# The root of the output norm spread over the channels by two fp32r products per chunk, in place of one in fp32

## The edit

`rr` is still taken by the power, then rounded to fp32r (`rrh`), and the remainder `rr - rrh` is kept as `rrl`, both by POOL. `spread` multiplies each with the identity, in fp32r, into the same columns of the bank. A copy of the identity in fp32r is made once by VectorE at the start. On POOL the root of head d moves ahead of the scaled masks of level 4 and 8.

```diff
+        rrh = sb("rrh", [P, NC], F32R)
+        rrl = sb("rrl", [P, NC], F32R)
+        idr = sb("idr", [P, P], F32R)
...
                 now(pe, u, "rr_ok")
                 for c in range(NC):
-                    last = mm(bS[:, c * P:(c + 1) * P], rr[:, c:c + 1].to_broadcast([P, P]), const(K_ID, P),
-                              start=True, stop=True)
+                    cols = bS[:, c * P:(c + 1) * P]
+                    mm(cols, rrh[:, c:c + 1].to_broadcast([P, P]), idr[:, :], start=True, stop=False)
+                    last = mm(cols, rrl[:, c:c + 1].to_broadcast([P, P]), idr[:, :], start=False, stop=True)
                 last.then_inc(S["rb_mm"], 1)
...
             now(pe, gu, "xT_ok")
+            pe.wait_ge(S["idr_ok"], 1)
...
                 now(ve, u, "st_mm")
-                before(ve, u, "rr_ok")
+                before(ve, u, "rr_raw")
...
             last.then_inc(S["zeros_ok"], 1)
+            constant_wait(ve)
+            nc.vector.tensor_copy(idr[:, :], const(K_ID, P)).then_inc(S["idr_ok"], 1)
             layer_norm(gu)
...
-                GT(rr[:, :], st[:, :], const(K_NHALF, NC), ALU.pow).then_inc(S["rr_ok"], 1)
+                GT(rr[:, :], st[:, :], const(K_NHALF, NC), ALU.pow).then_inc(S["rr_raw"], 1)
+                now(gp, u, "rr_raw")
+                nc.gpsimd.tensor_copy(rrh[:, :], rr[:, :]).then_inc(S["rr_hi"], 1)
+                now(gp, u, "rr_hi")
+                GT(rrl[:, :], rr[:, :], rrh[:, :].bitcast(F32), ALU.subtract).then_inc(S["rr_ok"], 1)
...
                 up(a, 2)
-                scaled_masks(a, 1)
                 if d:
                     scales(d)
+                scaled_masks(a, 1)
                 spare(a.h, 2)
```

More of the change, by code:

```diff
@@ L214, in build @@
             "POOL": ["wf_lo", "wh_lo", "g_sum", "os_ok", "kl2", "kl4", "kl8", "kl16", "kl32", "kl64", "kl128", "nh_ok",
-                     "mb0", "mb1", "mb2", "wo_ok", "rr_ok"],
+                     "mb0", "mb1", "mb2", "wo_ok", "rr_raw", "rr_hi", "rr_ok"],
         }
@@ L232, in build @@
                 "wsum_ok", "wsum_mm", "scales_ok", "decay_ok", "zeros_ok",
-                "below_ok", "ternary_ok", "sum_0",
+                "below_ok", "ternary_ok", "sum_0", "idr_ok",
                 "ffn_mm", "ffn_gate", "ffn_u", "ffn_hid", "hid_hi", "hid_lo"]
```

## The program it belongs to

```python
o = scan of the delta rule                      # per token and head, 128 channels
g2 = (hidden_states @ Wga @ Wgb)
normed = o * rsqrt(mean(o * o, -1) + EPS) * norm_w
o = normed * sigmoid(g2)
return o @ Wo                                   # summed over the 16 heads
```

## Baseline

| what | before |
|---|---|
| time, median of 3 runs | 508.08 us (507.4 to 510.11) |
| span of the profiled execution, slowest core (1) | 506.7 us |
| spans of the 8 cores | 502.3 to 506.7 us |
| TensorE (PE) busy | 456.4 us, 90% |
| VectorE (DVE) busy | 399.2 us, 79% |
| ScalarE (ACT) busy | 337.3 us, 67% |
| POOL busy | 334.0 us, 66% |
| groups at `spread`, L565 | 128 records, 19.2 us busy |
| `scales`, L1500 | 16 operations, 16.2 us busy |

### Its profile

The page is one execution under the profiler, slowest core; times in us unless marked ns, Lnnn a source line. Parts: engine busy times, 40 slices in busy tenths (PEclk is TensorE's granted clock), DMA queues, the critical chain, the costliest instruction groups (busy, mean ns, idle before and its releaser), DMA issues. The chain is left out here.

```text
span 506.7 us, 22609 instructions; the slowest of 8 cores (502.3 to 506.7 us)
## 1 busy us (share of the span) xinstructions
PE 456.4 (90%) x9298; PEld 351.4 (69%) x9298; DVE 399.2 (79%) x921; ACT 337.3 (67%) x701; POOL 334.0 (66%) x470
## 2 busy tenths in 40 slices
PE   1968689899999999999999999999999999999995
PEld 1556578677777676767676767676767676777773
DVE  5988884898898988898989898989898989743212
ACT  2464575587878787878787878787878786425130
POOL 2057586678787868687878787878787876642101
PEclk9978799899999999999999999999999999999996
DMA  8910000101010101010100101010101000000001
GB/s 242 327 51 7 1 2 1 39 8 40 8 39 8 41 8 39 9 41 11 38 19 32 36 13 39 8 39 10 39 8 41 8 4 10 3 8 1 3 2 43
DMA packets 6437, 16.83 MB, mean 33 GB/s; under 512 B 960, under 2 KB 3136, under 8 KB 5824
## 3 DMA queue, kind: packets, MB, share of 16 engines
q1 hardware_dynamic: 6336, 15.39, 9.9%
HBM read 14.86 MB, written 0.52 MB: 30 GB/s over the span
## 5 line engine op out<-in xcount | busy, mean ns | idle before, releaser
L1461 POOL TENSOR_TENSOR G<-G 128x256 f32<-128x256 f32 (+2 forms) x96 | 74.8, 779 | 65.3 <-PE bank L439 41.3
L1114 DVE SCALAR_TENSOR_TENSOR acc<-bank,smalls,acc 128x510 f32<-128x510 f32 x144 | 106.6, 740 | 7.5 <-ACT acc L804 5.6
L1150 DVE TENSOR_TENSOR KQ<-KQ,G 128x512 f32<-128x512 f32 (+1 forms) x112 | 75.1, 670 | 19.6 <-PE bank L448 9.8
L1469 POOL TENSOR_TENSOR KL<-KL,G 128x256 f32<-128x256 f32 x96 | 63.8, 665 | 8.4 <-PE bank L448 7.7
L439 PE MATMUL bank<-KQ,KL 128*64 128x64 f32 x1280 | 56.0, 230 | 12.2 <-POOL KL L1469 11.1
L872 ACT ACTIVATE M<-bank 128x256 f32<-128x256 f32 x80 | 30.2, 378 | 49.7 <-PE bank L470 43.6
L439 PEld LDWEIGHTS bank<-KQ,KL 128*64 128x64 f32 x1280 | 45.3, 139 | 22.7 <-issue 20.6
L371 PE MATMUL bank<-xh,whi 128*128 128x512 f32 x96 | 48.1, 501 | 2.5 <-POOL wlo L1505 1.6
L1492 POOL TENSOR_TENSOR mb<-cst,b2n 128x128 f32<-128x128 f32 x96 | 42.8, 465 | 10.6 <-DVE b2n L1137 10.6
L804 ACT ACTIVATE acc<-bank,smalls 128x512 f32<-128x512 f32 x48 | 33.0, 687 | 25.1 <-PE bank L373 24.6
L1505 POOL TENSOR_TENSOR wlo<-wraw,whi 128x128 fp32r<-128x128 f32 (+1 forms) x64 | 42.9, 691 | 7.5 <-ACT whi L943 7.5
(11 more groups left out here) (159 smaller groups left out, 1189.1 us busy)
## 6 DMA issues: line engine op xcount, KB each, us to landing
wraw<-wh_dram SPq DMA_DIRECT2D x16, 448.0 KB, 3.3
wo<-wo_dram SPq DMA_DIRECT2D x1, 2048.0 KB, 19.6
slots<-wup_dram SPq DMA_DIRECT2D x1, 1024.0 KB, 9.9
slots<-wgt_dram SPq DMA_DIRECT2D x1, 1024.0 KB, 12.7
slots<-wdn_dram SPq DMA_DIRECT2D x1, 1024.0 KB, 15.0
wgb<-wgb_dram SPq DMA_DIRECT2D x16, 64.0 KB, 1.9
xt<-x_dram SPq DMA_DIRECT2D x1, 512.0 KB, 3.6
out_dram<-xt SPq DMA_DIRECT2D x2, 256.0 KB, 2.2
```

Of the source, the lines that this page charges most:

```text
L1114: STT(a, s, smalls[:, u.h, c0 + 3 - j:c0 + 4 - j], a, ALU.mult, ALU.add).then_inc(S[f"cv{j}_{n}"], 1)
L1150: TT2(o, o, g, ALU.mult).then_inc(S[f"kq{2 * h}"], 1)
L1461: GT(G[2 * h][:, :].unsqueeze(2), g2[:, :, 0, :], g2[:, :, 1, :], ALU.mult)
L1469: GT(o, s, g, ALU.mult).then_inc(S[f"kl{2 * h}"], 1)
```

## Measured

About level: a run takes 0.36% more time than it did.

| what | before | after |
|---|---|---|
| time, median of 13 runs each | 507.4 us | 509.4 us |
| ratio after to before | | 1.0036, 95% interval 1.0019 to 1.0052 |
| time forecast | | 508.7 us, 504 to 515 |
| span of the profiled execution, slowest core | 506.7 us | 507.0 us |
| PE busy, POOL busy | 456.4, 334.0 us | 455.4, 342.2 us |

The kernel is slower by 0.36%, 1.8 us by the ratio. The loss is small, so it has to be looked for stage by stage and on every core; the spans of the two slowest cores, 506.7 and 507.0 us, don't show it.

A forecast was written before the change was run, and what follows sets the result against it. The prediction took TensorE, 90% busy, to set the order, so the pace of the spread's eight products counts. It summed 508.1 + 0.5 in the tail + 0.1 for the products = 508.7 us, range 504 to 515.

The forecast's parts named there:

- The fp32r products save nothing: Spread in each head: weight loads set 0.11 to 0.12 us per product; between 0 and +1 us over 16 heads.
- fp32r streams 128 columns at 0.22 us each: Spread products: 0.22 us instead of 0.11, adding 0.88 us per head, 522 us in all; chance of slower 0.3.
- fp32r weights load faster: Spread products: weights load in half the time, saving 0.4 us per head, 502 us in all; chance of faster 0.2.
- POOL in the steps costs nothing: Steady heads: two more POOL operations, 0.4 to 0.5 us with waits, swallowed by 1.56 us of POOL idle time.
- The copy of the identity at the start: Kernel start: the copy lies in the start's wait for other results; no time added to the sum.
- The tail, +0.5 us: Last head: its products wait for the longer root on POOL with nothing to hide it, +0.5 us.
- The forecast sum of +0.6 us: Whole kernel: +0.5 us in the tail and +0.1 us for the products.
- its base, 508.1 us: Whole kernel: the starting time, 508.1 us, to which the forecast added its terms.
- same: Whole kernel: the outcome of about unchanged time, chance 0.5, beside faster 0.2 and slower 0.3.

## Looking back

### Why the prediction was nearly right, and what it missed

**The fp32r products save nothing: right.** The change spreads the root by eight fp32r products per head instead of four fp32 products, which leave two records each. The prediction held that the load of 128 columns of weights, not the columns that stream, sets how fast the products follow. Eight fp32r products start 0.11 us apart at full clock, as the eight records of the four fp32 products did. Products of 16 columns go at 0.11 us as well. Two rivals, that fp32r streams 128 columns at 0.22 us each and that fp32r weights load faster, both fell by the same number. Only the first distance is longer, 0.17 us, so that a head's eight products take 0.95 us in place of 0.91; that isn't seen in the length of the steps. The Trainium skill, page "TensorE: Matmul & The Clock Gate", section "LDWEIGHTS (loading the stationary operand)", gives a weight load as its columns divided by 1.2, in ns, which makes an estimate of 107 ns for 128 columns. The distance in the trace at full clock, 0.11 us, agrees; at half clock it is 0.21 us, and there the measurement decides.

**POOL in the steps costs nothing: right.** The prediction let the two new POOL operations, which split the root (the power -0.5) into two parts, vanish in POOL's idle time. The copy and the subtraction take 0.19 and 0.20 us, and with their waits the products can start 0.53 us later after the root; the root itself was moved ahead of the mask product, so the parts were there 0.6 us before TensorE came to them in a steady step. POOL's idle time further on in the step shrank from 1.56 to 0.84 us. Most steps last 24.68 to 24.71 us before and after. With the last head alone put back to the old way, and the whole change left in the 15 others, the kernel took 507.88 us beside 507.8 (ratio 1.0005, 0.9984 to 1.0025). The copy of the identity at the start was put at nothing too, and the first head's sums start at 116.0 us after and 116.2 before.

**The tail, +0.5 us: the mechanism right, the size too small.** The sum had half a microsecond for the last head's products waiting on the longer root. The wait was right to 0.03 us: root to first product 1.60 us in place of 1.07. What the term left out is what the wait did to TensorE's clock. The trace of the kernel before showed that the clock can fall there: on its slowest core the eight records of the last head's spread took 1.81 us, against 1.16 us in a step, at a granted clock that went from 1.00 to 0.50. The tail leaves TensorE empty several times, 1.16 us before the sums, 0.33 us before the spread, 0.78 us behind it; the change made the second of these 0.86 us. In the profiled execution of the kernel before two of eight cores fell from 2.4 to 1.2 GHz in this stretch, in that of the kernel after all eight did. On a core that falls early the output products last 3.78 us instead of 1.99, and from the last sums to the first addition of the output it is 7.2 us. At full clock it is 4.93 us without the two operations and 5.46 us with them.

**The main cause of the outcome is this tail: two operations on 128 by 4 elements in the last head's chain, 0.5 to 0.6 us by themselves and some 1 us through the granted clock.** Those two operations alone, put into the last head of the kernel before with all products left in fp32, gave 510.23 us beside 507.8 (ratio 1.004, 1.0019 to 1.0061), which is the whole loss. With TensorE's gaps in the tail filled by products that nobody reads, no core fell in the profiled executions, and the changed kernel took 507.84 us, the ratio to the unfilled kernel before 0.9997; the kernel before, filled in the same way, took 506.9 us. The mean span of a core then differs by 0.61 us between the two (503.08 and 503.69), in place of 1.70 (503.67 and 505.37). The same holds within one series of runs: with the two operations alone the mean span was 505.31 us, 1.64 more than before. That the clock stayed up where the gaps were filled agrees with the Trainium skill, page "TensorE: Matmul & The Clock Gate", section "What's actually happening": the throttled state is the default, and activity lifts it.

The forecast sum of +0.6 us was a third of the measured 1.8 us. That the forecast time, 508.7 us, lies only 0.7 us below the measured 509.4 is in part luck: its base, 508.1 us from 3 runs, was 0.7 us above the median of 13 runs, 507.4, and this made up for half of the 1.4 us by which the sum fell short of the difference of the medians, 2.0 us. The range, 504 to 515 us, and "same" as the likeliest case held, but a range of 11 us says little about a change of 1.8.

**What stays open.** How often a core falls in a given kernel. With the two POOL operations alone, one of eight cores fell in the profiled execution, with the whole change all eight, yet the two kernels have the same mean span and the same mean clock over their runs. A profile is one draw; the share of some 1 us rests on the means over the runs and on the filled pair. Nor is it known which of the tail's gaps decides. In the changed kernel the clock fell 1.9 to 2.4 us after the start of the last sums on five cores, about while the products still waited for the root (they start at 2.35 us), and at 3.1 to 5.1 us on three; on the two cores of the kernel before that fell it was 2.1 and 2.3 us, when the products were already running (from 1.82 us). The means of the changed kernel come from another series of runs than those of the others, which is one more reason not to read tenths from them.

### What to carry to other kernels

At full clock products with 128 columns of weights followed each other every 0.11 us with 128 and with 16 moving columns alike, so a cheaper data type for so few columns bought nothing here, and two fp32r products in place of the two records of one fp32 product were an even exchange; what decides is then what the split costs elsewhere. A helper that is free in every steady step can lie bare in the last one: look at the tail by itself and, where it is bare, keep the old form there (that brought the time back to 507.88 us here, no better than the 507.8 before). When something makes TensorE wait longer near the end, price what comes behind it at half the clock as well, and try a few unread products in the gaps, which gave 2 us in the changed kernel and 1 us in the one before (by the ratios, 1.0036 to 0.9997 and 1 to 0.9979; the interval of the last reaches from 0.9958 to 1.0).

### What the runs showed of the hardware that was not expected

A wait that was 0.53 us longer came back as 1.8 us of time, because the slower clock, once it was there, held through nearly all products that were left: the eight records of the last head's output projection took 3.78 us at 1.2 GHz and 1.99 us at 2.4 GHz. The mean granted clock of a whole span barely tells it, 0.9772 against 0.9805, as the tail is 1 to 2% of the span.

The eight products of the spread at half clock start 0.21 us apart instead of 0.11; these are from the last head on core 3 of the changed kernel:

```profile
498.05 0.41 PE L569 MATMUL bank<-idr,rrh 128*128 128x128 f32 x1
498.16 0.33 PEld L570 LDWEIGHTS bank<-idr,rrl 128*128 128x128 f32 x1
498.27 0.41 PE L570 MATMUL bank<-idr,rrl 128*128 128x128 f32 x1
```

Products with the same weights' size and 512 moving columns start 0.42 to 0.43 us apart at half clock (granted clock 0.50 on the same core at this time):

```profile
60.66 0.63 PE L374 MATMUL bank<-xh,whi 128*128 128x512 f32 x1
61.08 0.63 PE L375 MATMUL bank<-xl,whi 128*128 128x512 f32 x1
61.51 0.63 PE L376 MATMUL bank<-xh,wlo 128*128 128x512 f32 x1
```

So an estimate for the streaming of 128 columns at half clock is 0.11 us, a quarter of that. It isn't the streaming that holds the pace at 0.21 us; the weight load, which sets it, is slowed by the lower clock as well.
